# Order of VectorE's preparation and the two rows' state updates at the end of a chunk of a delta-rule recurrence

## The edit

VectorE's `prepare_slot` at the end of each of the 64 chunks stands behind the update of row 0 and ahead of that of row 1. Instructions, operands and semaphores are the same; the other engines' programs are unchanged.

```diff
                     solve(cc, 0, 3)
                     dve_masks(dve, cc + 1, 1)
                     solve(cc, 1, 3)
+                    update(cc, 0)
                     prepare_slot(dve, ch, both, f, 1 - f % 2, NB * c + NB - 1)
-                    update(cc, 0)
                     update(cc, 1)
                     work(3)
```

## The computation

```python
B, T = 2, 1024            # two batch rows
H, DK, DV, K = 8, 64, 128, 4
q, k, v = (silu(conv(x @ W.T)) for each of q, k, v)
a = sigmoid(x @ Wa.T + ba);  beta = sigmoid(x @ Wb.T + bb)
def step(S, ins):
    q_t, k_t, v_t, a_t, b_t = ins
    read = einsum('bhk,bhkv->bhv', k_t, S)
    err = read - v_t
    S = a_t[:, :, None, :] * S - b_t[:, :, None, None] * k_t[..., None] * err[:, :, None, :]
    return S, einsum('bhk,bhkv->bhv', q_t, S)
```

## Baseline

| | |
|---|---|
| time, median of 3 runs | 2588.8 us |
| the profiled execution: time, span | 2591.12 us, 2589.3 us |
| mean granted clock of TensorE | 0.942 of full speed |
| busy over the span: TensorE, VectorE, ScalarE, GpSimd | 87%, 59%, 41%, 18% |
| recurrence, about | first 1300 us of the span |

### Profiler output for the unedited kernel

One profiled execution on the slowest core, in us unless ns is written; L12 is line 12 of the kernel. 1 busy time (PEld: TensorE's weight loads), 2 busy tenths in 40 slices (PEclk: granted clock), 3 DMA queues, 4 the chain that ended last, 5 costly groups with the idle time before them and its releaser, 6 DMA issues. The chain is left out here.

```text
span 2589.3 us, 44842 instructions
## 1 busy us (share of the span) xinstructions
PE 2260.6 (87%) x16524; PEld 1728.4 (67%) x16524; DVE 1531.3 (59%) x3305; ACT 1060.7 (41%) x2983; POOL 457.1 (18%) x868
## 2 busy tenths in 40 slices
PE   4888888888888888888849799999999999969997
PEld 3777777777777777777746556555556656666675
DVE  7566777667777666767747645545545545533334
ACT  2555445555444554544522344344344434412121
POOL 6321233322133332233310000000000000000000
PEclk9999999999999999999959899989989989989998
DMA  3111111011111011111010000000000000010000
GB/s 139 34 34 34 27 33 26 18 34 34 33 28 27 20 31 34 34 26 34 9 58 1 0 1 1 2 1 1 1 2 1 1 2 1 1 66 1 1 0 16
DMA packets 76174, 54.81 MB, mean 21 GB/s; under 512 B 6201, under 2 KB 72897, under 8 KB 74945
## 3 DMA queue, kind: packets, MB, share of 16 engines
q1 hardware_dynamic: 75968, 52.04, 7.6%
HBM read 50.45 MB, written 1.57 MB: 20 GB/s over the span
## 5 line engine op out<-in xcount | busy, mean ns | idle before, releaser
L1410 DVE TENSOR_REDUCE b_nmax<-ps 128x1 f32<-128x1024 f32 (+7 forms) x256 | 194.1, 758 | 325.0 <-PE ps L1310 324.2
L1306 PE MATMUL ps<-b_kT,b_qT 64*128 64x512 f32 (+3 forms) x768 | 327.8, 535 | 17.3 <-issue 15.4
L1377 ACT ACTIVATE b_prob<-ps,b_nmax 128x1024 f32<-128x1024 f32 (+7 forms) x256 | 189.7, 741 | 342.3 <-DVE b_nmax L1410 342.2
L785 DVE TENSOR_TENSOR prod<-ps,mt 128x128 f32<-128x128 f32 x512 | 148.4, 290 | 294.2 <-PE ps L662 242.7
L328 PE MATMUL ps<-xT,taps 128*128 128x128 f32 x2176 | 299.0, 280 | 0.6 <-ACT vd L379 0.6
L501 POOL TENSOR_TENSOR di<-di 128x128 f32<-128x128 f32 x240 | 130.4, 543 | 786.1 <-DVE di L430 768.5
L328 PEld LDWEIGHTS ps<-xT,taps 128*128 128x128 f32 x2176 | 265.1, 191 | 4.3 <-ACT vd L379 0.9
L653 PE MATMUL ps<-ident,w 128*128 128x128 f32 x512 | 159.7, 312 | 108.1 <-DVE w L788 106.6
L746 ACT COPY wt<-ps 32x128 f32<-32x128 f32 x512 | 129.3, 255 | 242.9 <-PE ps L653 235.4
L1306 PEld LDWEIGHTS ps<-b_kT,b_qT 64*128 64x128 f32 x768 | 127.2, 191 | 120.0 <-issue 103.2
L1039 PE MATMUL ps<-xTn,f_w 128*128 x352 | 167.4, 611 | 24.9 <-PEq L948 18.5
(11 more groups left out here) (204 smaller groups left out, 4140.6 us busy)
## 6 DMA issues: line engine op xcount, KB each, us to landing
decay<-ends_dram SPq DMA_DIRECT2D x256, 128.0 KB, 5.0
wtap<-in_taps SPq DMA_DIRECT2D x4, 1024.0 KB, 11.6
f_w<-in_f_w SPq DMA_DIRECT2D x2, 2048.0 KB
f_w<-in_f_w SPq DMA_DIRECT2D x2, 768.0 KB, 5.2
xT<-in_xT SPq DMA_DIRECT2D x2, 512.0 KB, 13.6
stream<-in_x_tok SPq DMA_DIRECT2D x1, 1024.0 KB, 12.4
wkv<-in_w_kv_up SPq DMA_DIRECT2D x1, 1024.0 KB, 8.0
out<-stream SPq DMA_DIRECT2D x4, 256.0 KB, 2.5
```

The costliest lines, as they stand in the source:

```text
L1306: mm = pe.matmul(bank[:, 0:c1 - c0], lhsT=qT[rows, f, b * T + i * P:b * T + (i + 1) * P], rhs=kT[rows, f, b * T + c0:b * T + c1], start=Tr ...
L1377: nc.scalar.activation(prob[:, u % 2, 0:n], src, ACT.Exp, bias=nmax[:, u % 4:u % 4 + 1], accum_out=total[:, w % 4, h:h + 1]).then_inc(sems ...
L1410: nc.vector.tensor_reduce(nmax[:, u % 4:u % 4 + 1], src, axis=AX.X, op=ALU.max, negate=True).then_inc(sems["max_done"], 1)
```

## Forecast, written ahead of the run

The prediction took VectorE to bound the kernel at a chunk's end; 48 x 0.5 = 24 us plus 16 x 0.75 = 12 us made 36 us slower, so 2625 us, 8 times in 10 within 2602 to 2645 us.

## Timing with the edit

The kernel now needs 0.93% more time.

The changed kernel takes 2616.0 us (median of 4 runs, 2610.7 to 2616.6) where the kernel before, on the same chip, takes 2590.2 us: a ratio of 1.0093 with a 95% interval of 1.0076 to 1.0110, that is 24 us slower (20 to 28; the medians stand 26 us apart). The forecast was 2625 us, 36 us slower.

What follows compares the result with a forecast made beforehand.

Steps and rivals of the forecast that it cites:

- The bared gap: Ends of c = 0, 1, 2: VectorE's 1.54 us wait for row 0's product loses its preparation, about 1.05 us more.
- TensorE gives back about 0.55 us at the head behind: Behind c = 0, 1, 2: row 0's start runs during preparation, row 1's state product begins at once, not 0.63 us late.
- all of the 1.15 us less a hidden wait, 0.75 us: End of c = 3: the 1.15 us preparation lands behind row 0's product, less about 0.4 us hidden wait; 16 x 0.75 = 12 us.
- The 1.42 us wait: End of c = 3, kernel before: VectorE already idles 1.42 us for row 0's product.
- 24 us from 48 x 0.5: Chunks c = 0, 1 and 2: each taken as 0.5 us slower after what TensorE gives back, 24 us in all.
- Nothing comes back at the head of c = 0: Behind the c = 3 end, VectorE's further preparation follows directly, so TensorE returns nothing of the 0.75 us.

## Afterwards

### Why the prediction was right in direction and its loss half again too large

Below, a chunk's end is the stretch from its last solve to row 1's written state, and a head the stretch from there to the next chunk's last solve; times are per chunk, averaged over the 16 groups of the traces.

The measured outcome, 24 us slower (ratio 1.0093; 2616.0 against 2590.2 us), has one main cause: VectorE idles bare between its last solve and row 0's product, about 1.3 us at each c = 1 end (waits of 0.69 and 0.60 us), a gap that preparation filled before; less the wait of 0.34 us that the preparation now hides, that is about 1 us per end. With the first instruction of each preparation put back into that gap, and the rest left between the updates, the kernel took 2567.0 us, 49 us less than the changed kernel and 23 us less than the one before; by the ends and heads at equal clock, about 12 of the 49 and 13 of the 23 us came with the granted clock.

- **The bared gap, about 1.05 us at the ends of c = 0, 1 and 2.** Right in mechanism and nearly in size: the c = 0 and c = 1 ends grew by 0.99 and 1.21 us. Of the 1.21 us about 0.17 is not the gap: one VectorE instruction of each c = 1 end now meets a GpSimd instruction and takes longer, row 0's decay multiply 0.97 us for 0.69 or the preparation's first 0.92 us for 0.68. Without that it is 1.04 us.
- **TensorE gives back about 0.55 us at the head behind.** Right: 0.53, 0.58 and 0.58 us. Row 1's state product waited 0.63 us behind a ring part after its state was ready, and 0.06 us after the change.
- **For c = 3, all of the 1.15 us less a hidden wait, 0.75 us.** Measured 1.32 us on average, but at a lower granted clock (0.929 for 0.955 over the c = 3 chunks). Where the clock is 1.00 through the end, it takes 4.96 us in the old order and 5.59 us in the new one: 0.63 us, 10 us in all where the forecast had 12. The 1.42 us wait that this term started from was read in an end at a clock of 0.72; at 1.00 the same wait is 0.32 us.
- **The step that failed: 24 us from 48 x 0.5, which gave c = 2 the same cost as c = 0 and 1.** It took a preparation's length to be the same wherever it stands. Moving it at c = 2 made the end 0.20 us longer, not 1.05, because the preparation's multiply of 128x768 (L439) fell from 1.997 to 0.972 us: at its old place it ran into GpSimd's gate multiply. With that gate multiply cut from two times 512 columns to two times 8, the kernel before itself became 15 us faster (2575.0 us), with L439 at 0.958 us; and with the same cut in both kernels the c = 2 end costs 1.04 us in the new order. So 1.04 - 0.20 = 0.84 us per group, 13 us of the loss, was given back in this way, by chance: L439 gained 1.03 us, and row 0's decay multiply, which now meets the gate multiply, lost 0.17 us (0.88 for 0.71). With the new order at c = 2 alone the kernel was even faster than before, 2578.3 us (ratio 0.9968, 0.9946 to 0.9989).
- **Nothing comes back at the head of c = 0.** It fell by 0.74 us, 12 us in all, with the granted clock of these chunks, 0.873 to 0.995. This head follows the clock in every kernel measured, whatever its order: 14.56, 14.21, 14.13, 14.06, 13.73 and 13.47 us at 0.853, 0.873, 0.893, 0.901, 0.957 and 0.995. At equal clock nothing comes back, as forecast: in the c = 0 chunks with a clock of 1.00 this head is 13.41 us behind a c = 3 end in the old order (three groups of the kernel with the new order at c = 2 alone) and 13.43 us in the changed kernel. The lower clock at c = 3 took 16 x (1.32 - 0.63) = 11 us of it again, so the clock's net part is about 1 us.

The sum closes. Ends of 0.99, 1.04, 1.04 and 0.63 us less heads of 0.53, 0.58 and 0.58 us are 2.01 us per group, 32 us. The collisions with GpSimd take 0.84 us off at c = 2 and add 0.17 us at c = 1, 11 us less in all, and the clock takes about 1 us. That leaves 20 us, which is what lies between the two spans. The forecast of 36 us was close to the first term, 4 us above it, and lacked the second.

The Trainium skill, page "SBUF — State Buffer", section "Who interferes with whom", says that VectorE and GpSimd share a pair of ports, that a VectorE instruction with two SBUF inputs contends with a GpSimd instruction that reads SBUF, and that the shared pair is an exclusive lock, so that the order of issue decides which one blocks. The trace agrees: L439, with two SBUF inputs, started at 815.06 under a gate multiply that ended at 816.24, and ended at 817.06, 0.82 us later, near the 0.97 us that it takes undisturbed.

What remains open is why the clock's low stretches moved from the c = 0 chunks to the c = 3 chunks. No run set it apart; what is put down to the clock is read from ends and heads of the same order at different granted clocks, and not shown by a run that changed the clock alone.

### What to carry to other kernels

Find the gap that an engine's own work fills before you move that work: what it covered of a wait is laid bare when it goes. Fill the gap with just as much as fits, and put the rest where it covers the next round trip; here that beat both whole orders by 23 and 49 us, of which about 10 and 37 us are left when the clock's part is taken off. Compare a stretch of two kernels at the same granted clock before its length is put down to the order. Ask of each moved VectorE instruction with two SBUF operands which GpSimd instruction it will meet at its new place and which it meets at its old one, since its duration may double: 0.97 against 2.00 us here.

### What the runs showed of the hardware

- A VectorE `tensor_tensor` of 128x768 f32 with both inputs in SBUF took 2.00 us beside a GpSimd multiply and 0.96 us without; one of 128x512 took 1.51 us beside it and 0.69 us without. The state sum of the same size, which reads one of its inputs from PSUM (L799), stayed at 0.69 us on average in all kernels, also where it ran beside a GpSimd instruction (811.48 beside L478 in the changed kernel).
- A VectorE `tensor_scalar` of 128x1024 f32, with one input and the output in SBUF (L433 in the changed kernel), took 0.92 us in the seven groups in which it started beside a GpSimd `tensor_tensor` (L478), and 0.68 us in the other nine.
- The delay is not one-sided: the two gate multiplies of GpSimd took 3.85 us together (814.34 to 818.19) beside L438 and L439 in the kernel before, and 2.50 us in the changed kernel, where row 0's decay multiply is the only instruction with two SBUF inputs that they met.
- TensorE, busy for 86 to 87% of the span, still ran part of the c = 0 or c = 3 chunks at its lower level. Ahead of such stretches the traces have idle times of about 2 us (1.96 us up to 843.86 before, 1.91 us up to 847.03 after), while VectorE works off preparation. Such an idle time does not always bring the lower level: before, one of 1.90 us up to 604.22 was followed by a c = 3 end at 1.00. In chunks c = 1 and 2 the granted clock was 1.00 throughout.
